# Three partial sums in DRAM instead of two, and weight transfers issued three at a time, in a gated cross-attention and mixture-of-experts kernel

**Trace summary.** One profiled execution on the slowest core, in us unless ns is written; L12 is line 12 of the kernel. 1 busy time (PEld: TensorE's weight loads), 2 busy tenths in 40 slices (PEclk: granted clock), 3 DMA queues, 4 the chain that ended last, 5 costly groups with the idle time before them and its releaser, 6 DMA issues.

```text
span 288.2 us, 5125 instructions
## 1 busy us (share of the span) xinstructions
PE 224.6 (78%) x1055; PEld 174.5 (61%) x1056; DVE 122.9 (43%) x517; ACT 86.0 (30%) x237; POOL 157.9 (55%) x145
## 2 busy tenths in 40 slices
PE   7929995969510389999899999999999999994000
PEld 7828773856400157777677777777777777772000
DVE  3568973726700034434344444444443444441015
ACT  3244221000000033444334444444444444432000
POOL 6033775773777604434546556566766566666620
PEclk9766999795965599999999999999999999999555
DMA  5999999999984449979976675768676756444478
GB/s 145 242 227 243 348 283 307 274 298 305 312 306 163 154 112 318 283 199 247 221 148 118 116 144 100 119 111 130 109 125 97 123 109 106 54 55 56 54 186 287
DMA packets 41854, 52.84 MB, mean 183 GB/s; under 512 B 5576, under 2 KB 36648, under 8 KB 41832
## 3 DMA queue, kind: packets, MB, share of 16 engines
q1 hardware_dynamic: 25080, 30.59, 37.9%
q0 software_dynamic: 12128, 17.86, 33.5%
q10 hardware_dynamic: 4624, 4.15, 5.8%
HBM read 31.31 MB, written 21.27 MB: 182 GB/s over the span
## 4 chain that ended last, share of the span: by engine, by line
PE 63%; issue 8%; DVE 8%; DMA 8%; ACTq 6%; another core or an unknown queue 2%; ACT 2%; SPq 1%; POOL 0%; POOLq 0%; DVEq 0%
PE pG L697 26%; PE pY L711 19%; PE pH L705 5%; PE pX L691 5%; PE pY L646 4%; PE pG L635 4%; DMA sum_dram<-rows,idx 3%; DMA badj<-in_L_xattn_b_dram 3%; ACTq L258 2%; ACTq L245 2%; DMA wgu<-sum_dram 2%; DMA sum_dram<-key,idx 1%; ACTq L249 1%; SPq L340 1%
## 5 line engine op out<-in xcount | busy, mean ns | idle before, releaser
L697 PE MATMUL pG<-wgu,sdown 128*128 x256 | 88.1, 467 | 13.6 <-issue 13.6
L413 POOL DMA_INDIRECT sum_dram<-xnT,idx x32 | 49.6, 1551 | 45.8 <-DMA sum_dram<-xnT,idx 22.9
L711 PE MATMUL pY<-wd,sup 88*128 x256 | 65.8, 379 | 0.0
L697 PEld LDWEIGHTS pG<-wgu,sdown 128*128 128x128 f32 x256 | 44.6, 194 | 28.3 <-issue 14.9
L401 POOL DMA_INDIRECT rows_dram<-rows,row_i x48 | 47.2, 984 | 26.2 <-issue 13.5
L1028 DVE COPY sup<-pH 88x256 f32<-88x256 f32 x64 | 26.9, 420 | 65.9 <-PE pH L705 59.4
L711 PEld LDWEIGHTS pY<-wd,sup 88*128 88x128 f32 x256 | 43.5, 190 | 3.7 <-issue 0.2
L413 POOL DMA_INDIRECT sum_dram<-rows,idx x16 | 24.8, 1548 | 14.9 <-ACT xnT L526 5.4
L512 ACT ACTIVATE sdown<-pX 128x256 f32<-128x256 f32 x64 | 24.0, 377 | 26.2 <-issue 25.5
L517 ACT ACTIVATE sgate<-pG 128x176 f32<-128x176 f32 x64 | 20.3, 318 | 35.9 <-PE pG L697 28.6
L705 PEld LDWEIGHTS pH<-ident,sgate 128*88 128x88 f32 x128 | 20.4, 161 | 16.4 <-DVE sgate L1024 1.5
(11 more groups left out here) (166 smaller groups left out, 232.1 us busy)
## 6 DMA issues: line engine op xcount, KB each, us to landing
wd<-in_L_ffn_down_w_dram SPq DMA_DIRECT2D x8, 704.0 KB
wgu<-in_L_ffn_gate_w_dram SPq DMA_DIRECT2D x8, 704.0 KB
wgu<-in_L_ffn_up_w_dram SPq DMA_DIRECT2D x8, 704.0 KB
rows<-rows_dram SPq DMA_DIRECT2D x20, 144.5 KB
xg<-rows_dram ACTq DMA_DIRECT2D x16, 144.5 KB
rows_dram<-zeros SPq DMA_DIRECT2D x8, 289.0 KB, 4.5
xg<-rows_dram SPq DMA_DIRECT2D x16, 144.5 KB
sum_dram<-zeros POOLq DMA_DIRECT2D x2, 1152.0 KB
```

Of the source, the lines that this page charges most:

```text
L413: pool.indirect_dma_start(sums_dram[INTO[s]][:, :], bass.IndirectOffsetOnAxis(ap=idx[:, s:s + 1], axis=0), y[s], None, compute_op=ALU.add) ...
L697: ins = nc.tensor.matmul(pG[par][:, 0:2 * M].rearrange("t (g m) -> t g m", g=2), xT[:, par, k, :], wgu[:, bass.ds(e, 1), :, k, :].rearrang ...
L711: ins = nc.tensor.matmul(pY[par][:, 0:H], hT[0:MI, par, i, :], wd[:, bass.ds(e, 1), i, :], start=(i == 0), stop=(i == I - 1))
```

**Old kernel.**

| | us |
|---|---|
| median of 3 runs | 291.35 (290.32 to 291.81) |
| the profiled execution, its own time | 290.08 |
| its span in the trace | 288.2 |
| PE busy | 224.6 (78% of the span) |
| POOL busy | 157.9 (55%) |
| DVE busy | 122.9 (43%) |
| ACT busy | 86.0 (30%) |

**Task.**

```
x = x + tanh(g_xattn) * (0.6 * sigmoid(si + sj + b) + 0.4 * layernorm(x))
xf = layernorm(x).reshape(1024, 256)
combine[t, e] = score of expert e for token t, for 6 chosen of 32 experts, else 0
eo[e] = (silu(xf @ gate_w[e]) * (xf @ up_w[e])) @ down_w[e]        # 256 -> 176 -> 256
x = x + tanh(g_ffn) * (sum_e combine[:, e] * eo[e] + shared(xf))
```

**Change tried.**

`SUMS` becomes 3. The first 12 slots of a round go through the three sums in turn, the last four alternate between sums 0 and 1, so that the order of loading back (`LEFT`) becomes 2, 0, 1. There is one more clearing transfer, one more set of four loads back, one more set of four additions on DVE, and 24 semaphores for the weights instead of 8. SP waits, from the fourth weight transfer on, for the landing of the transfer three before it (`FLOW` = 3), just ahead of each issue.

```
-SUMS = 2
+SUMS = 3
...
-    LAG = 2
+    FLOW = 3
...
-    INTO = [0, 1] * (ROUND // SUMS)
+    INTO = [s % SUMS for s in range(ROUND - 4)] + [0, 1, 0, 1]
...
-        s_expw = [sem(f"s_expw{i}") for i in range(8)]
+        s_expw = [sem(f"s_expw{i}_{part}") for i in range(8) for part in range(3)]
...
-            def weights_there(i):
-                sp.wait_ge(s_expw[i], 48)
-                sp.sem_inc(s_ready, BATCH)
+            def weights_there(n):
+                sp.wait_ge(s_expw[n], 16)
+                if n % 3 == 2:
+                    sp.sem_inc(s_ready, BATCH)
...
             def weights(i, part):
+                n = 3 * i + part
+                if n >= FLOW:
+                    weights_there(n - FLOW)
...
             for i in range(AHEAD):
                 for part in range(3):
                     weights(i, part)
-                if i >= LAG:
-                    weights_there(i - LAG)
-            for i in range(AHEAD - LAG, 4):
-                weights_there(i)
...
             for i in range(AHEAD, 8):
-                weights(i, 0)
-                if i - LAG >= 4:
-                    weights_there(i - LAG)
-                for part in (1, 2):
+                for part in range(3):
                     weights(i, part)
...
-            for i in range(8 - LAG, 8):
-                weights_there(i)
+            for n in range(24 - FLOW, 24):
+                weights_there(n)
```

More of the change, by code:

```diff
@@ L280, in weights @@
                     sp.dma_start(wd[:, es, :, :].rearrange("p e i c -> p e (i c)"),
-                                 down_w[es].rearrange("e (p i) c -> p e (i c)", i=I)).then_inc(s_expw[i], 16)
+                                 down_w[es].rearrange("e (p i) c -> p e (i c)", i=I)).then_inc(s_expw[n], 16)
                 else:
@@ L286, in weights @@
                     sp.dma_start(wgu[:, es, part - 1, :, :].rearrange("p e k m -> p e (k m)"),
-                                 (gate_w, up_w)[part - 1][es].rearrange("e (p k) m -> p e (k m)", k=K)).then_inc(s_expw[i], 16)
+                                 (gate_w, up_w)[part - 1][es].rearrange("e (p k) m -> p e (k m)", k=K)).then_inc(s_expw[n], 16)
             for i in range(AHEAD):
```

**Forecast.** PE was taken to bound the tile stage, with POOL's adds lagging behind it. The profiled 290.08 us less 8.0 at the end, other terms 0, gave 282.1 (283.4 from the median); forecast 282.5 us, range 268 to 289.5.

**Outcome.** The kernel now needs 2.7% less time.

The change took the time from 291.84 us (median of 10 runs, 290.32 to 294.27) to **283.93 us** (10 runs, 282.46 to 286.76): a ratio of 0.9726, 95% interval 0.9681 to 0.977. The prediction was 282.5 us, range 268 to 289.5. Medians here are over all runs of a kernel and ratios over its fast runs alone, so the two can differ a little. So the two profiles show a gain of 4.0 us where the medians show 7.9, and they have to be read by stages.

A forecast was written before the change was run, and what follows sets the result against it.

The forecast's parts named there:

- What bounds it: Tile stage: PE bounds it, busy 50 of 50 us; it keeps its length, gains lie before its start or behind its end.
- POOL's delay comes of the wait for the add two before, and three sums end it: POOL's last add starts 11.3 us after its scaled result; with three sums it would start within 4 us.
- The end moves by 8.0 us: After the last tiles: earlier adds let SP load the sums back sooner; 8.1 us computed, 8.0 taken.
- and 3.83 us to the landing: Last four slots' adds: each was taken to land 3.83 us after its start on POOL.
- so they are free: Third sum's four loads back and four DVE additions: 2.8 us if uncovered, costed at 0 as DVE idles 18.05 us.
- The third clear at 0: Front: one more clearing issue on POOL and 1.18 MB for the DMA engines, costed at 0, at worst 3.7 us.
- Three weight transfers under way at 0: SP's weight issues: 21 added waits ahead of its tile loads, costed at 0.
- The base: Starting time for the sum: profiled execution's 290.08 us gives 282.1; the median, 1.3 us above, gives 283.4.
- The slow stretch goes as well: Rival, before the tiles: a shorter weight queue saves up to 18 us more, time 264 to 280; chance 0.16.
- The front gets longer: Rival, before the tiles: third clear pushes places back 3.7 us, with slow register steps; time 284 to 294, chance 0.17.
- The adds do not overlap better: Rival, POOL's adds: three under way land proportionally later, 7.3 us; gain 0 to 2.3, time 288 to 290, chance 0.07.
- if landings rise above 5 us near the end: Sign against the prediction: adds near the end landing later than 5 us after their start.

The follow-up runs named there:

- the second profile: The changed kernel run again unaltered, profiled a second time, on the chip of the last experiments: 284.52 us, ratio 0.9681 against the kernel before.

**Why the prediction came close, and where it missed.**

- **What bounds it.** Right. PE's tile stage is unchanged, the last result comes at the same time, and the gain lies behind it.
- **POOL's delay comes of the wait for the add two before, and three sums end it.** Right, and shown by undoing and doing it alone: with two sums the last add is 10.5 to 14.1 us behind, with three sums and nothing else 4.9. POOL is level from the 27th add on, "long before tile 60". The bound behind it was too low, though. The earlier trace rows hold not all 64 adds but the 12 whose landing the trace tells in full (slots 9, 11 and 13), so "the longest landing of 6.7 us" left out the first adds. At the first landing's 8.6 us three adds under way are 2.9 us per add, more than PE's 2.45, and POOL does fall back by up to 3.5 us until the landings shorten (in the kernel before, those told are 4.5 to 6.7 us between 120 and 150 us and 3.7 to 5.0 between 150 and 250).
- **The end moves by 8.0 us.** Mis-sized. The step that failed is "and 3.83 us to the landing", together with "so they are free" of the third sum's loads. They were costed against DVE's idle time only. They also share the DMA engines with the last adds: both landings on the chain took 5.80 and 4.62 us (slots 13 and 15; 4.71 and 4.14 for slots 12 and 14 in the second profile), against 3.85 and 3.78 with the loads left out, and 3.80 and 3.75 with the loads moved behind. So the last add is 5.4 us behind and not 3.4, and the tail is 19.8 in the mean and not about 17. The loads account for most of that; with them left out it is still 18.0. About 0.5 us of what remains lies behind the last loads: from sum 1's first load to the end of the span it is 284.2 - 274.15 = 10.0 us, where 288.2 - 278.59 = 9.6 were before. The tail's gain is 6.5 us by the means.
- **The third clear at 0.** Right as far as runs show: POOL's third group starts at 69.13 against 68.93, the last result is not later in the mean, and with a fourth clear the first product is no later either (99.19 us).
- **Three weight transfers under way at 0.** Right: alone they give a ratio of 0.9971 (0.9938 to 1.0004).
- **The base.** The sum gave 282.1 from the profiled execution and 283.4 from the median. With the tail's measured 6.5 us they would have been 283.6 and 284.9; the result lies between, and 282.5 was 1.4 us low. That the medians' gain of 7.9 us comes so near to 8.0 is in part luck: the tail gave 6.5 of it, and 1.1 have no place in the profiles.

The rivals. *The slow stretch goes as well* is out: ACT's steps still take 700 ns with the shorter weight queue. This is what the Trainium skill's rule would have ("DMA: Bandwidth & Descriptors", "Queues, rings and completion order": the DMA engines take turns between queues); the ratio of the weights alone agrees, though that ratio does not show the turns themselves. *The front gets longer* did not come: first products lay at 98.4 to 101.5 us with three sums and at 97.8 to 101.4 in the kernel before. *The adds do not overlap better* is out: POOL is level in the tile stage, and with no loads back beside them the last adds land in 3.8 us with three sums as well. What took 1.4 to 2.1 us of the tail's gain at the very end (18.0 against 19.4 to 20.1) is not the third sum as such but the loads. The prediction said it would be wrong "if landings rise above 5 us near the end": slot 13's add took 5.80 in the first profile; in the second the chain goes through slots 12 and 14, which took 4.71 and 4.14.

**What to carry to other kernels.**

Where an engine is idle but late, look whether it waits for the landing of its own earlier transfer to the same place; one more destination can take the whole delay away, and how much it gives is read from the lag at the end, not from busy shares. When a load is called free since its reader idles, ask also which transfers it runs beside: here they landed up to 2 us later for it, and up to 3 with more such loads. Once the lag is gone, more destinations only add loads back.

**What was not expected.**

- Register steps of 700 ns on ACT fell to 38 ns when POOL's places were held back, and the same places did not slow such steps when they ran beside the tiles; there ACT and PE stood still for stretches of 9 us instead. The slow steps are thus not simply a matter of POOL issuing at the time. Nor are they one line of ACT's: in the changed kernel's first profile 33 sequencer steps of SP and ACT at their tile loads take 0.65 to 0.73 us between 79.7 and 102.9 us, in the other profiles 23 to 33, and none with the places held back. What hands them out so slowly stays open.
- The accumulating adds keep a median landing of 3.8 us beside the tile stage's traffic (DMA share 0.65), but the first took some 8.6 us (DMA share 0.98), and late ones up to 7.0 us when loads back ran beside them.
